# Two loads for the packed constants, and a new step list, in an eight-core transformer kernel

**Trace summary.** One profiled execution on the slowest core, in us unless ns is written; L12 is line 12 of the kernel. 1 busy time (PEld: TensorE's weight loads), 2 busy tenths in 40 slices (PEclk: granted clock), 3 DMA queues, 4 the chain that ended last, 5 costly groups with the idle time before them and its releaser, 6 DMA issues.

```text
span 199.2 us, 3464 instructions; the slowest of 8 cores (197.2 to 199.2 us)
## 1 busy us (share of the span) xinstructions
PE 191.5 (96%) x1340; PEld 159.7 (80%) x1340; DVE 113.3 (57%) x239; ACT 114.7 (58%) x197; POOL 44.5 (22%) x54
## 2 busy tenths in 40 slices
PE   8599999989999999999999999999999999999995
PEld 8499879878898878678799789998988986575563
DVE  0035358688968647938466395896796791000243
ACT  2022537388475664666734969757287967859300
POOL 1011011241326200422235000000000490954000
PEclk9999999999999999999999999999999999999999
DMA  5899999999200000100060000000000000000001
GB/s 146 240 305 320 339 329 320 330 333 316 84 0 0 3 0 0 58 0 0 0 214 0 3 2 0 0 3 0 0 0 3 0 0 0 0 5 0 0 3 53
DMA packets 4770, 16.97 MB, mean 85 GB/s; under 512 B 529, under 2 KB 785, under 8 KB 4370
## 3 DMA queue, kind: packets, MB, share of 16 engines
q1 hardware_dynamic: 4754, 16.75, 26.1%
HBM read 16.49 MB, written 0.26 MB: 84 GB/s over the span
## 4 chain that ended last, share of the span: by engine, by line
PE 84%; DVE 5%; DMA 4%; ACT 3%; issue 2%; POOL 1%; SPq 0%; DVEq 0%; ACTq 0%
PE psum L290 13%; PE psum L1003 12%; PE psum L292 12%; PE psum L291 12%; PE psum L1135 4%; PE psum L1177 4%; PE psum L885 4%; PE psum L1061 4%; DMA pack<-in_packed 4%; PE psum L1233 4%; PE psum L906 2%; PE psum L897 2%; PE psum L973 2%; PE psum L1077 2%; DVE l_s L799 1%
## 5 line engine op out<-in xcount | busy, mean ns | idle before, releaser
L1003 PE MATMUL psum<-w12r 128*128 128x256 f32 x128 | 30.1, 381 | 0.0
L1003 PEld LDWEIGHTS psum<-w12r 128*128 128x128 f32 x128 | 23.4, 190 | 2.8
L290 PE MATMUL psum<-e_lo,xn_hi 128*128 128x256 f32 x64 | 18.3, 287 | 0.0
L291 PE MATMUL psum<-e_hi,xn_lo 128*128 128x256 f32 x64 | 18.1, 283 | 0.0
L292 PE MATMUL psum<-e_hi,xn_hi 128*128 128x256 f32 x64 | 18.1, 283 | 0.0
L448 POOL TENSOR_TENSOR part_sum<-part_sum,l_s 128x1024 f32<-128x1024 f32 x6 | 14.3, 2390 | 10.5 <-ACT l_s L595 9.9
L838 DVE RECIPROCAL rec<-psum 128x512 f32<-128x512 f32 x1 | 3.4, 3357 | 23.2 <-PE psum L1209 23.2
L564 ACT ACTIVATE w12r<-w12r,w_neg 128x255 f32<-128x255 f32 x32 | 14.0, 503 | 3.4 <-DMA w12r<-in_fw 3.4
L414 POOL TENSOR_TENSOR small<-small 128x2 f32<-128x2 f32 x16 | 11.5, 718 | 18.6 <-DVE small L654 17.5
L290 PE MATMUL psum<-xTD_lo,se_hi 128*128 128x256 f32 (+1 forms) x44 | 15.4, 349 | 0.0
L639 DVE BATCH_NORM_STATS2 small<-xs 128x6 f32<-128x256 f32 x32 | 12.0, 416 | 5.6 <-DMA xs<-in_x 5.2
(11 more groups left out here) (182 smaller groups left out, 474.9 us busy)
## 6 DMA issues: line engine op xcount, KB each, us to landing
w12r<-in_fw SPq DMA_DIRECT2D x16, 512.0 KB, 17.6
xs<-in_x SPq DMA_DIRECT2D x4, 256.0 KB, 12.6
slot_s<-in_slot SPq DMA_DIRECT2D x1, 1024.0 KB, 20.7
se_f<-in_slotT SPq DMA_DIRECT2D x1, 1024.0 KB, 21.9
w_f<-in_w SPq DMA_DIRECT2D x1, 1024.0 KB, 5.8
wo0s<-in_wo SPq DMA_DIRECT2D x1, 640.0 KB, 14.1
wk0s<-in_wk SPq DMA_DIRECT2D x1, 512.0 KB, 4.3
wq0s<-in_wq0T SPq DMA_DIRECT2D x1, 512.0 KB, 8.2
```

What stands on the lines that cost most here:

```text
L290: nc.tensor.matmul(outp, lhs[0], rhs[1], start=start, stop=False, skip_group_check=True)
L291: nc.tensor.matmul(outp, lhs[1], rhs[0], start=False, stop=False, skip_group_check=True)
L1003: last = mm(bank[5][:, m * D:(m + 1) * D], w12r[g % WBUFS][:, w1c + m * P:w1c + (m + 1) * P], w12r[g % WBUFS][:, w2c:w2c + D], start=c == ...
```

**Starting point.**

| what | value |
|---|---|
| timed runs | 200.73 and 204.36 us, median 202.55 |
| profiled execution | 201.16 us, span of the slowest core 199.2 |
| granted TensorE clock | 1.0 on all cores |
| TensorE busy | 191.5 us (96%) |
| VectorE, ScalarE, GpSimd busy | 113.3, 114.7, 44.5 us |
| TensorE busy, 0 to 4, 4 to 8 and 8 to 12 us | 3.02, 2.55 and 3.11 us |
| what the DMA engines moved in those | 122, 218 and 313 GB/s |

**Computes.**

```python
# x: (2, 1024, 256), ctx: (2, 64, 256), all float32
x = x + L0_xattn(layernorm(x), ctx)      # hc = ctx + positions; q = x Wq, k = hc Wk, v = hc Wv;
                                         # 8 heads, windowed softmax attention (4 windows), @ Wo + bo
x = x + L0_ffn(layernorm(x))             # 8 groups of tokens, each h1 = x W1^T + b1, h2 = h1 W2^T + b2
x = x + L1_xattn(layernorm(x), ctx, ctx) # 16 heads, sigmoid(q k^T * scale) v, @ Wo^T
x = x + L1_ffn(layernorm(x))             # soft mixture of 8 x 128 slots: logits, softmax over tokens,
                                         # slots, gelu(slots w1) w2, softmax over slots, combine
```

**Patch.** The columns of `packed` are put in a new order, context and positions first. They are loaded by a transfer of their own (`ld_ctx`, 384 columns, 192 KB), the first in the queue; the other 324 columns (162 KB) follow with `ld_pack` as the third. The addition for the keys waits for the first alone; two users of the rest get a wait of their own. The step list is a new one throughout. In its front one more warm-up block stands before `keys` and one fewer behind. On SyncE's queue the loads go context, `wk0`, rest of the pack, `wq0`, x.0, `wv0`, w.0.0, w.0.1 (before: `wk0`, pack, `wq0`, x.0, `wv0`, w.0.0, w.0.1), and among the later ones the third group's w.2.2, w.2.0 and w.2.3 now stand behind w.3.0 and w.3.3 of the fourth.

```diff
-ORDER = """warm.0 warm.4 ld_k0 warm.3 warm.5 keys keys_out warm.2 rstd.A.0 warm.6 heads_k ld_pack rstd.A.1 warm.1 values fold.0.0
-stats.A.0 aggr.A.0 fuse.0.0 normed.A.0 stats.A.1 fold.0.1 warm.7 xT.A.0 fuse.0.1 scores.0 xT_out.A.0 fuse.0.2 values_out
...
+ORDER = """ld_ctx ld_k0 warm.0 warm.6 warm.4 warm.2 warm.3 keys warm.5 heads_k rstd.A.0 warm.1 warm.7 values keys_out stats.A.0 fuse.0.0
+xT.A.0 aggr.A.0 normed.A.0 fuse.0.1 scores.0 stats.A.1 aggr.A.1 fuse.0.2 ld_pack rstd.A.1 normed.A.1 fold.0.0 fold.0.1 xT.A.1
...
-PACK = {"ident": P, "ctx": KT * P, "pe": KT * KEYS, "mask_k": P, "mask_v": PC, "gx": KT, "gs": KT, "w0": GROUPS * OC}
+PACK = {"ctx": KT * P, "pe": KT * KEYS, "ident": P, "mask_k": P, "mask_v": PC, "gx": KT, "gs": KT, "w0": GROUPS * OC}
+CTX_END = PACK["ctx"] + PACK["pe"]
...
             def load_pack():
-                sp.dma_start(pack[:, :], packed).then_inc(in_pack, 16)
+                sp.dma_start(pack[:, CTX_END:], packed[:, CTX_END:]).then_inc(in_pack, 16)
+
+            def load_ctx():
+                sp.dma_start(pack[:, 0:CTX_END], packed[:, 0:CTX_END]).then_inc(in_ctx, 16)
...
             def keys():
-                dve.wait_ge(in_pack, 16)
+                dve.wait_ge(in_ctx, 16)
...
             def l1_keys():
                 dve.wait_ge(l1_psum, 1)
+                dve.wait_ge(in_pack, 16)
...
                 if n == 0:
+                    pe_.wait_ge(in_pack, 16)
                     pe_.wait_ge(kT0_done, 1)
```

More of the change, by code:

```diff
@@ L48 @@
 WBUFS = 3
-ORDER = """warm.0 warm.4 ld_k0 warm.3 warm.5 keys keys_out warm.2 rstd.A.0 warm.6 heads_k ld_pack rstd.A.1 warm.1 values fold.0.0
-stats.A.0 aggr.A.0 fuse.0.0 normed.A.0 stats.A.1 fold.0.1 warm.7 xT.A.0 fuse.0.1 scores.0 xT_out.A.0 fuse.0.2 values_out
-rstd.A.2 aggr.A.1 stats.A.2 xT.A.1 heads_v rstd.A.3 scores.1 normed.A.1 scores_max.0 scores_out.0 ld_q0 xT.A.2 rstd.B.0
-aggr.A.2 heads_k_out probsT.0 fold.0.2 fuse.0.3 normed.A.2 softmax.0 softmax_sum.0 attend.0 softmax_rec.0 xT_out.A.1 scores.2
@@ new lines @@
+xT.A.0 aggr.A.0 normed.A.0 fuse.0.1 scores.0 stats.A.1 aggr.A.1 fuse.0.2 ld_pack rstd.A.1 normed.A.1 fold.0.0 fold.0.1 xT.A.1
+values_out rstd.A.2 stats.A.2 heads_v scores_max.0 scores_out.0 ld_q0 scores.1 heads_k_out rstd.A.3 aggr.A.2 softmax_sum.0
+xT_out.A.0 probsT.0 softmax_rec.0 fold.0.2 rstd.B.0 fuse.0.3 softmax_out.0 ld_x.0 xT.A.2 attend.0 normed.A.2 scores.2 softmax.0
+xT_out.A.1 l1_keys fuse.1.0 fuse.1.1 ld_v0 heads_v_out scores_max.1 scores_out.1 bias.0 fold.0.3 probsT_out.0 xT.A.3 xT_out.A.2
@@ new lines @@
+stats.A.3 csplit.0 softmax.1 aggr.A.3 probsT.1 wqo_lo xT.B.0 fold.1.0 fuse.1.2 fuse.1.3 softmax_sum.1 attend.1 fold.1.1 ffn.0
+attend_out.0 probsT.2 fold.1.3 stats.B.0 aggr.B.0 fold.1.2 softmax_rec.1 scores_max.2 softmax_out.1 normed.A.3 wqo normed.B.0
+ld_w.0.0 scores.3 attend.2 ld_w.0.1 scores_out.2 xT_out.A.3 fuse.2.0 probsT_out.1 l1_keys_out fuse.2.1 xT.B.1 xT_out.B.0
+softmax_sum.2 bias.1 fuse.2.2 xT.C.0 softmax.2 ffn.1 fold.2.2 softmax_rec.2 ld_x.1 softmax_out.2 probsT.3 csplit.1 probsT_out.2
@@ new lines @@
+fold.2.0 attend_out.1 fold.2.1 rstd.B.1 stats.B.1 l1_values aggr.B.1 ffn_out.0 scores_max.3 ld_x.2 fold.2.3 stats.C.0
+normed.B.1 aggr.C.0 fuse.2.3 attend_out.2 attend.3 squares.1 normed.C.0 stats.B.2 xT.B.2 xT_out.B.1 query.0 scores_out.3
+softmax_sum.3 softmax_rec.3 fold.3.0 rstd.C.0 fuse.3.0 softmax.3 rstd.B.2 softmax_out.3 se_scale ld_w.0.2 ffn.2 aggr.B.2
+normed.B.2 probsT_out.3 xT_out.C.0 squares.0 sig.0.0 xT.C.1 fuse.3.1 sig.0.1 ld_w.0.3 bias.2 ffn_out.1 csplit.2 query.1
+stats.C.1 xT_out.B.2 attend_out.3 rstd.C.1 rstd.B.3 fuse.3.2 val.0.1 l1_values_out aggr.C.1 query_out.0 normed.C.1 val.0.0
@@ new lines @@
+se_out.0 sig.1.0 fuse.3.3 fold.3.2 xT.C.2 fold.3.3 ld_o0 ffn_out.2 xT.B.3 fold.3.1 rstd.C.2 stats.C.2 aggr.C.2 proj.0
+sig_out.0.1 sig_out.0.0 stats.B.3 xT_out.C.1 sig_out.0.2 ffn.3 sig_out.0.3 aggr.B.3 normed.C.2 query_out.1 sig.1.1 normed.B.3
+query.2 se_out.2 val.1.1 se_out.1 val_out.0.1 bias.3 val.1.0 sig_out.1.1 rstd.D.0 sig.2.0 ld_w.1.0 xT.C.3 sig_out.1.0 ld_w.1.2
+proj_out.0 xT_out.C.2 stats.D.0 ffn_out.3 stats.C.3 csplit.3 xT_out.B.3 sig_out.1.3 aggr.C.3 aggr.D.0 se_out.3 sig_out.1.2
+rstd.C.3 query_out.2 normed.C.3 val_out.1.1 normed.D.0 sig_out.2.0 proj.1 proj_out.1 xT_out.C.3 sig.2.1 sig_out.2.1
@@ new lines @@
+normed_out.D.0 rstd.D.1 sig_out.2.2 stats.D.1 sig_out.2.3 query_out.3 val_out.2.1 query.3 aggr.D.1 xT_out.D.0 ld_b2 sig_out.3.1
+val.2.0 val.2.1 normed.D.1 xT.D.0 sig_out.3.0 proj_out.2 ld_x.3 ld_kv1 normed_out.D.1 sig.3.0 sig_out.3.2 proj.2 stats.D.2
+aggr.D.2 sig.3.1 sig_out.3.3 normed.D.2 L_part.0.0 val_out.3.1 rstd.D.2 ld_w.1.3 xT_out.D.1 xT.D.1 ld_w.1.1 val.3.0
+normed_out.D.2 proj_out.3 ld_qo stats.D.3 val.3.1 aggr.D.3 xT_out.D.2 normed.D.3 xT_out.D.3 L_out.0 L_out.1 L_part.1.0 scale.0
+proj.3 scale.1 xT.D.2 L_out.2 L_part.2.0 L_part.2.1 L_part.0.1 L_part.1.1 T_out.0 rstd.D.3 normed_out.D.3 xT.D.3 own T_out.1
@@ new lines @@
+L_part.1.2 scale.2 L_out.3 L_part.0.2 L_part.0.3 L_out.4 L_part.1.3 L_part.2.2 L_part.2.3 L.3 scale.3 L_out.5 part.1 top.1 T.0
+scale.4 T_out.2 part.2 T.1 L.4 T_out.3 L.5 T.2 T_out.4 S.0 T.3 T.4 w1.0 top.2 w1.1 scale.5 L_out.6 L.6 top.3 scale.6 top.4
+part.3 w1.2 S.1 T_out.5 T.5 L.7 ld_w.2.1 S_out.0 T.6 S.2 w1.3 T.7 L_out.7 top.5 hidden.0.0 top.6 scale.7 hidden.1.0 topT top.7
+S_out.1 hidden.2.0 spread T_out.6 S.3 T_out.7 S_out.2 hidden_out.0.0 hidden_out.1.0 hidden.3.0 topT_out fill.1 hidden_out.2.0
@@ new lines @@
+e2.0 part.4 hidden.0.1 shift.0 shift.1 e2.1 hidden.1.1 shift.2 hidden.2.1 twin e2.2 ld_w.3.0 shift.3 e2.3 shift.5 shift.4
+S_out.3 hidden_out.3.0 hidden_out.0.1 hidden_out.1.1 hidden_out.2.1 hidden.3.1 part.5 hidden_out.3.1 hidden.4.0 e2.4 ld_w.3.3
+ld_w.2.2 process.0.0 process.1.0 process.0.1 process.1.1 e2.5 e2.6 shift.6 ld_w.2.0 shift.7 part.6 ld_w.2.3 res hidden.4.1
+hidden.5.0 hidden_out.4.0 sums_out hidden.5.1 hidden.6.0 hidden.6.1 hidden.7.0 process.2.1 process.2.0 hidden.7.1 res_out
+hidden_out.4.1 hidden_out.5.0 ld_slot process.3.0 hidden_out.5.1 hidden_out.6.0 hidden_out.6.1 process.3.1 e2.7 hidden_out.7.0
@@ L88 @@
+hidden_out.7.1 procT_out.0 processedT.0 ld_w.3.2 sums procT_out.1 proc_out.0 proc_out.1 mix.0.0 finish processedT.1 ld_w.3.1
+ld_slotT mix.1.0 mix.0.1 mix.1.1 fill.0 part.7
 """
@@ L236, in pair @@
             return psum[:, b * 512:(b + 2) * 512]
-        in_pack, in_k0, in_v0, in_q0, in_o0, in_b2, in_kv1, in_qo, in_slot, in_slotT = (
-            sem(n) for n in ("in_pack", "in_k0", "in_v0", "in_q0", "in_o0", "in_b2", "in_kv1", "in_qo", "in_slot", "in_slotT"))
+        in_ctx, in_pack, in_k0, in_v0, in_q0, in_o0, in_b2, in_kv1, in_qo, in_slot, in_slotT = (
+            sem(n) for n in ("in_ctx", "in_pack", "in_k0", "in_v0", "in_q0", "in_o0", "in_b2", "in_kv1", "in_qo", "in_slot", "in_slotT"))
         in_x = [sem(f"in_x{i}") for i in range(GROUPS)]
@@ L375, in load_slotT @@
                 sp.dma_start(se_f[:, :], slotT).then_inc(in_slotT, 16)
-            steps = {"ld_pack": load_pack, "ld_k0": load_k0, "ld_v0": load_v0, "ld_o0": load_o0, "ld_q0": load_q0, "ld_x": load_x, "ld_w": load_w, "ld_b2": load_b2, "ld_kv1": load_kv1, "ld_qo": load_qo, "ld_slot": load_slot, "ld_slotT": load_slotT}
+            steps = {"ld_pack": load_pack, "ld_ctx": load_ctx, "ld_k0": load_k0, "ld_v0": load_v0, "ld_o0": load_o0, "ld_q0": load_q0, "ld_x": load_x, "ld_w": load_w, "ld_b2": load_b2, "ld_kv1": load_kv1, "ld_qo": load_qo, "ld_slot": load_slot, "ld_slotT": load_slotT}
             for name, *which in STEPS:
```

**Predicted.** TensorE was taken as the bound, busy 191.5 of 199.2 us. Scores about 2.2 us earlier, less 0.3 for new gaps, gave 1.9 off 201.1: 199.2 us, 8 times in 10 within 197.2 to 201.3.

**Effect.** Faster: a run takes 0.92% less time than it did.

The changed kernel takes 200.19 us (median of 43 timings; 202.84 for the kernel before in 42), 0.9908 of before, 95% interval 0.9888 to 0.9928: faster by 0.9%, or 1.9 us of 202.8. The two medians lie further apart, 2.65 us, since the ratio leaves the longest runs out; in runs with a granted clock of 0.998 or more on every core, timed side by side later, the gap is 1.0 us (201.06 us on average over 13 runs of before, 200.06 over 11 of the change). The profiled execution of the changed kernel took 199.59 us (201.16 before) and shows spans of 196.2 to 197.5 us; before, the latest core had 199.2. The granted clock is 1.0 on all cores in both.

The account below looks back on a forecast made before the run.

Parts of the forecast that it names:

- What bounds the start: Before the keys: warm-up blocks end near 6.55 us, keys start at 8.89, held by the 354 KB second transfer.
- Why the load was late: Packed load at the start: 354 KB took about 3.5 us, so 192 KB take 1.9 and weights land near 7.
- 1.2 us from earlier keys and 0.9 to 1.1 from the moved block, 2.2 together at the scores: TensorE's start: keys near 7.7 us instead of 8.89, one block fewer behind them, scores about 2.2 us earlier than 22.47.
- The block's term: Behind the keys: three warm-up blocks stand instead of four, one being worth 0.9 to 1.1 us.
- A microsecond or more of slack: Before the scores: query, value and first feed-forward weights gain nothing but still come in time, by their landings.
- The list's other moves as nothing, with 0.3 us for new gaps: Rest of the step list: moves win or lose some tenths, counted as nothing; 0.3 us taken off for new gaps.
- The way to the slower side: VectorE chain at 42 to 49 us does not move earlier, third group's weights delay the fuse: 2 us lost, 202.8 us.

**Why the prediction was right.**

It said 199.2 us, 1.9 us less than a before taken as 201.1; measured were 200.19 against 202.84 and a ratio of 0.9908, that is 1.9 us. The main cause is the one that it named: on the latest cores TensorE stood idle for up to 2.33 us ahead of the keys until the packed constants had landed. Three changes to the kernel before, each made alone, take that idle time away or fill it, and each brings about half of one per cent or a little more: context and positions loaded first, 0.9941 of before; the whole 354 KB load put first, 0.9935; one warm-up block moved ahead of the keys, 0.9949. In all three the latest core kept its 174.2 us from the scores to the end of the last matmul.

Three steps did not hold as worded, though, and that both differences are 1.9 us is partly luck. Between the two profiled executions the change gained 1.57 us (201.16 and 199.59), between the latest cores at the scores 1.64 us, and with a granted clock of 0.998 or more on every core, timed side by side, 1.0 us on average (201.06 and 200.06).

- **What bounds the start.** The claim was that TensorE waits at the keys for the packed constants, behind weights that are already there. It held: with the two loads alone, on the old step list, the addition ran by 3.82 us on every core instead of 5.74 to 8.54, the scores on the latest core began at 21.09 us instead of 22.47, and the time was 0.9941 of before (0.9915 to 0.9967). The new list without the early load gave 0.9972 (0.9943 to 1.0002). These intervals overlap; the traces tell the two apart: the list alone brought the latest core's scores to 21.66 us, but the stretch behind them grew from 174.2 to 175.1 us there.
- **Why the load was late.** The step priced it by bytes (354 KB in 3.5 us, so 192 KB in 1.9, and the weights near 7 us). The weights came as forecast (6.87 us on the slowest core), but the reason failed. First in the queue, 192 KB took 2.5 to 3.0 us from issue to landing over the eight cores, and all 354 KB, put first and not split, took 2.8 to 3.6; the keys then started by 7.61 us and the time was 0.9935 (0.9906 to 0.9965), not to be told from that with the split. On core 0 of the kernel before, the same load in second place had landed at 5.74 us and cost nothing. The place in the queue mattered, and with it how far the cores' landings spread (5.7 to 8.5 us in second place, 3.6 to 4.4 in first). In the changed kernel the key weights stand second, and theirs spread as well, from 4.7 to 7.0 us after the issue. Why a load in second place spreads so was not settled.
- **1.2 us from earlier keys and 0.9 to 1.1 from the moved block, 2.2 together at the scores.** The sum is nearly right for a core that had waited the full 2.3 us: the scores of core 1, the slowest before, went from 22.47 to 20.46 us. The time follows the latest core, and there it was 1.64 us (22.47 to 20.83), because the latest core is now another. The keys, forecast near 7.7 us, start between 7.00 and 8.44, on every core without a wait behind the five warm-up blocks, which last 6.1 to 7.6 us. The block's term is confirmed: moved alone, it brought core 1's scores to 21.47 us, 1.0 us earlier, and the time to 0.9949 (0.9920 to 0.9977).
- **"A microsecond or more of slack" in the next weights.** Wrong on the core that sets the time. On core 2, its slowest, the changed kernel waits 0.56 us for the query weights and 0.27 us for the first folded weights; without these two, as an estimate (20.83 less 0.83), its scores would have begun near 20.0. The slack had been 2.2 us for the first folded weights (done at 15.10 us, used at 17.32 on the slowest core before), but these weights did not stay where they were: their fold on ScalarE starts 1.7 us later, first the slowest core before, then core 2 after:

```profile
14.19 0.91 ACT L564 ACTIVATE w12r<-w12r,w_neg 128x255 f32<-128x255 f32 x2 [2.88 <-DMA w12r<-in_fw]
...
15.88 0.91 ACT L568 ACTIVATE w12r<-w12r,w_neg 128x255 f32<-128x255 f32 x2 [6.49 <-DMA w12r<-in_fw]
```

- **The list's other moves as nothing, with 0.3 us for new gaps.** Right as a sum on the slowest core (174.2 us from scores to end before and after), wrong as a description. The list removes a wait of TensorE of 0.64 us near 44 us and leaves 173.4 to 173.5 us on cores 0, 3 and 4; the others lose some or all of it to loads that now come too late for an earlier TensorE, as core 1 does, which waits 0.65 us for folded weights at 34 us. By time the whole change (0.9922, 0.9889 to 0.9956, when timed again beside its parts) and the loads alone can't be told apart.
- **The way to the slower side** had the chain through VectorE between 42 and 49 us standing still and the third group's weights coming late. The first did not happen, since that chain moved with TensorE (its normalisation `lnB`, at 48.09 us on the slowest core before, runs at 46.29 on the slowest after); no wait of that size for the third group's weights shows.

**What to carry to other kernels.**

A wait at the start is read on all cores, not on the slowest alone: here the same load cost one core nothing and another 2.3 us, and a change that removes it brings the latest core to the level of the rest and no further. Before a load is split, it is worth trying to move it to the front whole; when the first hold is gone, look at once at the landings of the next loads, for they take back part of the gain. A filler block standing behind a wait can be moved into it, which here gave half a per cent without touching a transfer.

**What the runs showed that was not expected.**

In these traces a long GpSimd instruction holds up VectorE, and which VectorE instruction it hits depends on a few tenths of a microsecond. While GpSimd's 2.4 us subtraction over 128x1024 runs, a multiplication of two SBUF tiles takes 2.15 us instead of 0.43, and a normalisation (`lnB`) 2.8 us instead of 0.73. With the subtraction cut to 64 columns the multiplication took 0.43 us on every core and TensorE's 0.63 us of waiting went; for `lnB` there is no such run, only the coincidence: where GpSimd began 0.2 to 0.3 us after it, it took 2.8 us, and where GpSimd began about 0.5 us after it or later, 0.74. The multiplication on core 2 of the kernel before:

```profile
40.58 2.38 POOL L440 TENSOR_TENSOR wqo_lo<-wqo_f,wqo_hi 128x1024 fp32r<-128x1024 f32 x1 [4.82 <-ACT wqo_hi L460]
...
41.09 2.16 DVE L743 TENSOR_TENSOR probs<-probs,small 128x256 f32<-128x256 f32 x1
...
43.31 0.44 PE L982 MATMUL psum<-pack,probs 128*128 128x128 f32 x2 [0.64 <-DVE probs L743]
```

In the same stretch VectorE's bias addition into PSUM and its small reciprocal beside it kept their 0.42 and 0.23 us. The Trainium skill, page "SBUF — State Buffer", section "Who interferes with whom", says that a VectorE instruction with two SBUF inputs contends with a GpSimd instruction that reads SBUF, and calls the ports that the two engines share an exclusive lock; the trace agrees: the multiplication starts at 41.09 us, 0.5 us into GpSimd's instruction, and ends at 43.25, behind GpSimd's end at 42.96.

In the list of before this collision fell on the probabilities on all eight cores; the new list moves GpSimd's instruction ahead, where it mostly meets an instruction that nobody waits for (`kc_lo`, 1.21 us on core 2 after, with no wait of TensorE behind it):

```profile
36.57 2.35 POOL L444 TENSOR_TENSOR wqo_lo<-wqo_f,wqo_hi 128x1024 fp32r<-128x1024 f32 x1 [1.45 <-ACT wqo_hi L464]
...
37.99 1.21 DVE L633 TENSOR_TENSOR kc_lo<-kc_f,kc_hi 128x256 fp32r<-128x256 f32 x1 [0.48 <-ACT kc_hi L464]
```

With the constants in one late load the same list hit `lnB` on six of eight cores and TensorE waited 1.4 to 1.5 us. So what the list gives depends on when the loads land. Whether the gains of the two parts add is not shown: the loads alone gave 0.9941, the list alone 0.9972 and both 0.9908, or 0.9922 when timed again, each uncertain by about 0.003.
